# A routed layer's second half reordered over four matmul banks, and its last scatters set off by counts taken from the data

## The chip, the cores and the metric

The kernel runs on one core of a Trainium2 chip. The metric is the device time of one execution in microseconds (us), and lower is better. Engines are named as in the profile: PE (TensorE), DVE (VectorE), ACT (ScalarE), POOL (GpSimd) and SP (SyncE). PEld is PE's weight load, and an engine's name with a q is its sequencer.

## What is computed

Cut to what matters here (B = 4 batches, 512 tokens each, width 256, 8 experts):

```python
x = x + tanh(g_xattn) * attention(layernorm(x), ctx)          # autocorrelation attention
h = layernorm(x)
probs = softmax(h @ router_w.T + router_b)                    # 8 experts
top1, weight = argmax(probs), max(probs)
y = (h @ expert_w[top1].T + expert_b[top1]) * weight
out = x + tanh(g_ffn) * y
```

Each token goes through one expert, the one with the largest probability. Which one depends on the data.

## The kernel before

The first part (up to about 127 us of the profile) is the attention. It works batch by batch with matrix products against Fourier tables. The routed layer runs in two rounds: round 0 has batches 0 and 1, round 1 has batches 2 and 3. A round has 1,024 tokens, which are 8 blocks of 128 (TILES).

One round goes like this. `turn_tokens` transposes the tokens on PE, and `logits` gives the router's scores. DVE's `router` makes a mask of chosen experts, and PE's `ranks` counts with it. DVE's `slots` turns the counts into each token's place in an order sorted by expert. POOL's `scatter` writes 8 blocks of token rows to that place in DRAM (`sorted_x`), and SP reads them back in four loads of two sorted blocks each (`xs`, semaphores `xs_in`). A sorted block can hold tokens of several experts, so the work is cut into 15 pieces (PIECES), each one expert on one block. DVE's `pieces` works out which expert and which block each piece has and writes it as integers; PE, ACT and DVE each load 15 of them into registers (one register load each and round).

Then, in pairs of pieces k = 0 to 7: ACT normalises two blocks (`blocks_norm`), PE transposes them into a PSUM bank (`turn_blocks`), ACT copies them out (`blocks_out`), ACT copies each piece's block to a small ring (`pieces_out`), PE multiplies it with its expert's weights (`experts`), and DVE multiplies the product with the token's share and adds it onto the block's rows (`pieces_final`, which counts `final_ok`). DVE's `shares` makes the weights of a round ahead of its first product. A piece's share is zero for tokens of other experts. Last, POOL's `finish_blocks` scatters each block's rows from SBUF to their place in the output, one indirect DMA for each block.

In the kernel before, `turn_blocks` has one bank (bank 0) and `experts` two (1 and 7), so a third pair waits for DVE to have used the first. The register loads stand at the head of each round on PE and ACT. Block n is scattered when n + 8 pieces are final, which is enough for any data:

```python
for n in blocks:
    wait(pool, "final_ok", r, n + E)
```

`hold_clock` is two matmuls of zeros with 512 columns each, which write nothing that is read. The order of work on each engine is written out by hand at the end of each engine's block, and each engine runs its list in order.

Of the kernel before, what the change touches and what calls it, by code (L numbers as in the profile page):

```python
# [25 lines left out]
P = 128  # L26
B, L, D = 4, 512, 256
# [46 lines left out]
ONCE = """table_in small_in rest_in wq_in wk_in wvo_in inv_in cnt_in pick_in ew_in gate_ok token_ok tables_in scattered0 scattered1 out_done tables_ok whi_ok wlo_ok pick_ok  # L74
    ebhi_ok eblo_ok ebpart_ok eb_ok zero_ok dc_ok bo_ok mean_done rw_ok""".split()

# [48 lines left out]
def build(nc, x, ctx, wqk, wvo, ew, fwd_table, inv_table, small_in, counts, head_pick, sort_tables, out):  # L125

    es = ExitStack()
    with es:  # L128
# [16 lines left out]
        odd_ps = [bank[3], bank[5]] * 2  # L145
        block_ps = bank[0]
        expert_ps = [bank[1], bank[7]]

# [90 lines left out]
        whose_int = sb("whose_int", [P, 2, 16], U32)  # L239
        half_int = sb("half_int", [P, 2, 16], U32)  # L240
        row_int = sb("row_int", [P, 2, 16], U32)
        early = sb("early", [P, TILES * WIDE])
# [74 lines left out]
        def _(pool):  # L317
# [43 lines left out]
            def finish_blocks(r, blocks):  # L361

                for n in blocks:
# [3 lines left out]
                                            rows[:, 0:D], None).then_inc(s["out_done"], 16)  # L367

            pool.memset(zero[:, :], 0.0).then_inc(s["zero_ok"], 1)
            weights_low(0)  # L370
# [20 lines left out]
            finish_blocks(0, range(TILES))  # L391
            finish_blocks(1, range(TILES))

        @block.scalar
        def _(act):
# [120 lines left out]
            def blocks_out(r, k):  # L516
                wait(act, "q_done", B - 1)
                wait(act, "sum_done", B - 1)
                wait(act, "block_turned", r, k + 1)
                act.copy(halves[r][:, 2 * k * D:2 * (k + 1) * D], block_ps[:, :]).then_inc(s["bt_ok"], 1)  # L520

# [69 lines left out]
            tokens_out(2)  # L591
            log_root(2, "var2_ok", "ln2_ok", "rs2_ok")
            tokens_out(3)
            log_root(3, "var2_ok", "ln2_ok", "rs2_ok")
            router(1)
            for r in range(2):
                blocks_norm(r, 0)
                blocks_norm(r, 1)
                half = blocks_of_pieces(r)
                for k in range(PAIRS):  # L600
                    if k < TURNS:
                        blocks_out(r, k)
                    pieces_out(r, k, half)
                    if k + 2 < TURNS:
                        blocks_norm(r, k + 2)

        @block.vector
        def _(dve):
# [230 lines left out]
            def pieces(r):  # L839

                def square(t, axis):
# [50 lines left out]
            def pieces_final(r, k, rows):  # L892
                wait(dve, "block_done", r, k + 1)
                wait(dve, "share_ok", r)
                for n in range(2 * k, min(2 * k + 2, PIECES)):
                    row = xs[r][:, bass.ds(rows[n], 1)].rearrange("p a w -> p (a w)")[:, 0:D]
                    wait(dve, "final_ok", r, n)
                    dve.scalar_tensor_tensor(row, expert_ps[k % 2][:, n % 2 * D:n % 2 * D + D], share[:, r, n:n + 1], row,  # L898
                                             ALU.mult, ALU.add).then_inc(s["final_ok"], 1)
# [71 lines left out]
        def _(pe):  # L971
# [190 lines left out]
            def turn_blocks(r, k):  # L1162

                wait(pe, "n_ok", B - 1, 3)
                wait(pe, "bt_ok", r, k)
                wait(pe, "norm_ok", r, 2 * k + 2)
                for h in range(2 * C):
                    mm = nc.tensor.transpose(block_ps[:, h * P:(h + 1) * P], normed[k][:, h * P:(h + 1) * P], idn)  # L1168
                mm.then_inc(s["block_turned"], 1)

            def experts(r, k, whose):

                if r == 0 and k < 2:
                    wait(pe, "n_ok", B - 1) if k == 0 else wait(pe, "wflo_ok", 1)
                else:
                    wait(pe, "final_ok", r, 2 * (k - 1)) if k >= 2 else wait(pe, "final_ok", r - 1, (PIECES - 1, PIECES)[k])
                pe.wait_ge(s["ew_in"], 16)
                pe.wait_ge(s["eb_ok"], 1)
                w = ew_raw[:, :, :].rearrange("p k (e d) -> p (k e) d", d=D)
                for n in range(2 * k, min(2 * k + 2, PIECES)):  # L1180
                    ps = expert_ps[k % 2][:, n % 2 * D:n % 2 * D + D]
                    matmul(ps, owner[:, r, n:n + 1].to_broadcast([P, P]), eb_sb[:, :], start=True, stop=False)  # L1182
# [63 lines left out]
            back_to_time(3)  # L1246
            logits(2)
            turn_tokens(3)
            logits(3)
            hold_clock(bank[0], 2)  # L1250
            ranks(1)
            hold_clock(bank[0], 2)
            for r in range(2):
                whose = experts_of_pieces(r)
                turn_blocks(r, 0)
                for k in range(PAIRS):
                    if k + 1 < TURNS:
                        turn_blocks(r, k + 1)
                    experts(r, k, whose)

# [56 lines left out]
```

## Time and profile before

| | us |
|---|---|
| median of 3 executions (lowest to highest) | 186.81 (185.61 to 188.4) |
| the profiled execution's own time | 187.45 |
| its span, first to last instruction | 185.6 |
| PE busy, of the span | 169.6 |
| POOL's last scatter starts | 181.63 |

The span is the time from the first to the last instruction of one profiled execution. The execution's own time is 1.85 us more. All positions below count from the start of the span.

### The profile page before, as it was taken

To read this page: it belongs to the slowest core of one execution; us is meant where nothing else is said; L and a number is where in the kernel's file an instruction comes from. 1 tells how busy PE (TensorE), PEld (TensorE's weight loads), DVE (VectorE), ACT (ScalarE), POOL (GpSimd) and SP (SyncE) were. 2 spreads that over 40 slices of the span, in tenths; PEclk is the share of its full clock that TensorE was granted. 3 is DMA by queue.
4 is the path that set the end of the run, shared out by engine and by line. 5 is a ranking of instruction groups with operands and counts; after the bars stand their busy time and mean duration, and the time that the engine had idled before them with its cause. 6 is when DMAs were issued, how large, how long until landed. Compare 5 with 4: busy or idle time off the path is not lost. (4 is left out here: it accounts for less than half of the span.)

```text
span 185.6 us, 2736 instructions
## 1 busy us (share of the span) xinstructions
PE 169.6 (91%) x856; PEld 134.4 (72%) x856; DVE 124.9 (67%) x367; ACT 72.9 (39%) x168; POOL 66.0 (36%) x63
## 2 busy tenths in 40 slices
PE   7989999999999999999999999895998999699930
PEld 7968676878856764877778888675955788588820
DVE  0699798998468976607779929998658445344530
ACT  2155784651717430333033211130343844595300
POOL 0027009074040622980003001378004756720672
PEclk9999999999999999999999879999559999999995
DMA  5998996000000000000000000023440326510131
GB/s 192 292 376 262 330 339 267 0 0 4 2 0 0 0 4 0 2 0 0 4 0 0 0 0 4 0 88 115 141 119 29 112 96 180 218 61 4 57 113 57
DMA packets 9374, 16.07 MB, mean 87 GB/s; under 512 B 944, under 2 KB 7344, under 8 KB 9104
## 3 DMA queue, kind: packets, MB, share of 16 engines
q1 hardware_dynamic: 7824, 11.66, 19.1%
q0 software_dynamic: 1536, 4.24, 6.3%
q8 instruction: 7, 0.11, 0.3%
q14 instruction: 7, 0.06, 0.1%
HBM read 11.66 MB, written 4.24 MB: 86 GB/s over the span
## 5 line engine op out<-in xcount | busy, mean ns | idle before, releaser
L1185 PE MATMUL bank<-ew_raw,k_sb 128*128 x120 | 29.9, 380 | 0.0
L353 POOL DMA_INDIRECT sorted_x<-x_rows,index x16 | 15.6, 973 | 18.8 <-DVE index L837 14.5
L1185 PEld LDWEIGHTS bank<-ew_raw,k_sb 128*128 128x128 f32 x120 | 20.5, 189 | 2.4
L340 POOL TENSOR_TENSOR vprod<-cc 128x512 f32<-128x512 f32 x4 | 6.5, 1621 | 34.4 <-DVE cc L661 34.4
L1106 PE MATMUL bank<-w_raw,vprod 128*128 128x256 f32 x64 | 16.6, 415 | 0.5 <-POOL vprod L342 0.5
L330 POOL TENSOR_TENSOR prod<-m 128x512 f32<-128x512 f32 x4 | 6.8, 1708 | 26.2 <-DVE m L661 26.2
L1106 PEld LDWEIGHTS bank<-w_raw,vprod 128*128 128x128 f32 x64 | 12.8, 207 | 3.4 <-POOL vprod L342 0.9
L1117 PE MATMUL bank<-ctx_sb,inv 128*128 128x256 f32 x64 | 14.8, 382 | 0.0
L1038 PE MATMUL bank<-x_f,w_raw 128*128 128x512 f32 x32 | 14.4, 592 | 0.0
L1182 PE MATMUL bank<-eb_sb,owner 128*128 128x256 f32 x30 | 13.4, 448 | 0.3 <-DVE early L898 0.3
L1117 PEld LDWEIGHTS bank<-ctx_sb,inv 128*128 128x128 f32 x64 | 11.8, 190 | 1.5
L898 DVE SCALAR_TENSOR_TENSOR v_sb<-bank,share,v_sb 128x256 f32 x15 | 7.3, 484 | 8.2 <-PE bank L1185 6.6
L611 DVE BATCH_NORM_STATS2 stats<-x_rows 128x6 f32<-128x256 f32 x32 | 11.2, 410 | 1.8 <-DMA x_rows<-x_dram 1.7
L366 POOL DMA_INDIRECT out_dram<-v_sb x8 | 7.7, 961 | 10.8 <-DVE v_sb L898 9.9
L898 DVE SCALAR_TENSOR_TENSOR early<-bank,share,early 128x256 f32 x15 | 7.3, 484 | 6.2 <-PE bank L1185 4.5
L348 POOL TENSOR_TENSOR x_rows<-x_rows,small 128x1024 f32<-128x1024 f32 x4 | 8.7, 2188 | 7.6 <-DVE xc L271 7.6
L998 PE MATMUL bank<-c_hi,w_hi 128*128 128x512 f32 x32 | 11.2, 426 | 0.2 <-ACT c_hi L426 0.2
L470 ACT COPY ctx_sb<-bank 128x512 f32<-128x512 f32 x8 | 4.7, 582 | 16.4 <-PE bank L1106 16.4
L1003 PE MATMUL bank<-c_lo,w_hi 128*128 128x512 f32 x32 | 10.2, 396 | 0.5 <-DVE c_lo L653 0.5
L1038 PEld LDWEIGHTS bank<-x_f,w_raw 128*128 128x128 f32 x32 | 6.0, 189 | 6.0 <-issue 5.7
L1000 PE MATMUL bank<-c_hi,w_lo 128*128 128x512 f32 x32 | 10.0, 393 | 0.0
L1140 PEld LDWEIGHTS bank<-rw_sb,xc 128*128 128x128 f32 x64 | 9.5, 229 | 0.6 <-issue 0.4
(184 smaller groups left out, 369.3 us busy)
## 6 DMA issues: line engine op xcount, KB each, us to landing
ctx_sb<-ctx_dram SPq DMA_DIRECT2D x4, 512.0 KB, 6.1
x_rows<-x_dram SPq DMA_DIRECT2D x4, 512.0 KB, 8.6
ew_raw<-ew_dram SPq DMA_DIRECT2D x1, 2048.0 KB, 11.3
early<-sorted_x SPq DMA_DIRECT2D x4, 261.0 KB, 3.7
v_sb<-sorted_x SPq DMA_DIRECT2D x4, 261.0 KB, 4.3
inv<-inv_table_dram SPq DMA_DIRECT2D x1, 1024.0 KB, 7.3
w_raw<-wqk_dram SPq DMA_DIRECT2D x2, 256.0 KB, 6.5
w_raw<-wvo_dram SPq DMA_DIRECT2D x1, 512.0 KB, 9.0
```

The lines of the kernel that those rows point to most:

```text
L353: pool.indirect_dma_start(sorted_x[r], bass.IndirectOffsetOnAxis(index[:, r, t:t + 1], 0), x_rows[:, 2 * r + t // S, t % S], None).then_in ...
L611: dve.bn_stats(stats[:, t], src(t)).then_inc(s[stats_ok], 1)
L898: dve.scalar_tensor_tensor(row, expert_ps[k % 2][:, n % 2 * D:n % 2 * D + D], share[:, r, n:n + 1], row, ALU.mult, ALU.add).then_inc(s["fi ...
L998: matmul(ps[:, :], w_hi[:, n, c, cols], hi[:, c], start=(c == 0), stop=False)
L1000: matmul(ps[:, :], w_lo[:, n, c, cols], hi[:, c], start=False, stop=False)
L1003: mm = matmul(ps[:, :], w_hi[:, n, c, cols], lo[:, c], start=False, stop=(c == C - 1))
L1038: mm = matmul(q_ps[m][:, :], w_raw[:, 0, c, m * P:(m + 1) * P], x_f[:, b % 2, c], start=(c == 0), stop=(c == C - 1))
L1106: mm = matmul(ps, vprod[:, b % 2, c, g].rearrange("p r j -> p (r j)"), w_raw[:, 3, c], start=(c == 0), stop=(c == C - 1))
L1117: mm = matmul(ps[:, n * D:(n + 1) * D], inv[:, g, n * P:(n + 1) * P], y_sb[:, b % 2, g], start=(g == 2 * h), stop=(g == 2 * h + 1))
L1140: mm = matmul(logit_ps[:, col:col + E], t_sb[b % 2][:, c, t * P:(t + 1) * P], rw_sb[:, c], start=(c == 0), stop=(c == C - 1))
L1182: matmul(ps, owner[:, r, n:n + 1].to_broadcast([P, P]), eb_sb[:, :], start=True, stop=False)
L1185: mm = matmul(ps, piece_x[:, n % 4, c], w[:, bass.ds(whose[n] + c * E, 1)].rearrange("p a d -> p (a d)"), start=False, stop=(c == C - 1))
```

## The change

The diff holds more than the wait for counts. Beside the kernel before, it changes these things:

- `experts` uses four banks (1, 7, 2, 3) and `turn_blocks` two (0, 4), with new waits to match.
- On PE a `hold_clock` is added between `logits(2)` and `turn_tokens(3)`. Round 0's register load moves from behind the `hold_clock` after `ranks(1)` to behind `logits(3)`. Round 1's load and its first `turn_blocks` move ahead of round 0's last `experts`.
- On ACT round 0's register load moves ahead of `tokens_out(3)`, round 0's first `blocks_norm` ahead of `router(1)`, and round 1's load and first two `blocks_norm` into round 0's last pairs. On DVE round 1's register load moves into round 0, behind pair 4.
- DVE gets three small instructions (`last_pieces`), which give for each block the number of final pieces, round 0's 15 included, after which it is complete.
- In round 1 POOL loads these 8 numbers into registers, one load each. For each block it then waits on the register in a one-column addition (`passed_on`) that stands ahead of the scatter.

```diff
-        block_ps = bank[0]
-        expert_ps = [bank[1], bank[7]]
+        block_ps = [bank[0], bank[4]]
+        expert_ps = [bank[1], bank[7], bank[2], bank[3]]
...
+            def finish_by_counts(blocks):
+
+                pool.wait_ge(s["last_ok"], 1)
+                last = [pool.value_load(last_int[0:1, n:n + 1], min_val=PIECES + n + 1, max_val=PIECES + n + E) for n in blocks]
+                for n in blocks:
+                    pool.wait_ge(s["final_ok"], last[n])
+                    pool.tensor_tensor(passed_on[:, n:n + 1], zero[:, 0:1], zero[:, 1:2], ALU.add)
+                    rows = xs[1][:, n]
+                    pool.indirect_dma_start(out, bass.IndirectOffsetOnAxis(rows[:, TOKEN:EXPERT].bitcast(U32), 0),
+                                            rows[:, 0:D], None).then_inc(s["out_done"], 16)
...
-            finish_blocks(1, range(TILES))
+            finish_by_counts(range(TILES))
...
+            first = blocks_of_pieces(0)
             tokens_out(3)
             log_root(3, "var2_ok", "ln2_ok", "rs2_ok")
+            blocks_norm(0, 0)
             router(1)
-            for r in range(2):
-                blocks_norm(r, 0)
-                blocks_norm(r, 1)
-                half = blocks_of_pieces(r)
-                for k in range(PAIRS):
-                    if k < TURNS:
-                        blocks_out(r, k)
-                    pieces_out(r, k, half)
-                    if k + 2 < TURNS:
-                        blocks_norm(r, k + 2)
+            blocks_norm(0, 1)
+            for k in range(TURNS):
+                blocks_out(0, k)
+                pieces_out(0, k, first)
+                if k + 2 < TURNS:
+                    blocks_norm(0, k + 2)
+            pieces_out(0, 4, first)
+            second = blocks_of_pieces(1)
+            pieces_out(0, 5, first)
+            pieces_out(0, 6, first)
+            blocks_norm(1, 0)
+            pieces_out(0, 7, first)
+            blocks_norm(1, 1)
...
+            def last_pieces():
+
+                wait(dve, "expert_ok", 1, 4)
+                dve.tensor_tensor(past[:, :, :], where[:, :].unsqueeze(1).to_broadcast([P, TILES, PIECES]),
+                                  table["place"].unsqueeze(2).to_broadcast([P, TILES, PIECES]), ALU.is_le).then_inc(s["past_ok"], 1)
+                dve.wait_ge(s["past_ok"], 1)
+                dve.tensor_reduce(past_sum[:, :], past[:, :, :], AX_X, ALU.add).then_inc(s["pastsum_ok"], 1)
+                dve.wait_ge(s["pastsum_ok"], 1)
+                dve.tensor_scalar(last_int[:, :], past_sum[:, :], float(PIECES), None, ALU.add).then_inc(s["last_ok"], 1)
...
+            last_pieces()
             first = rows_of_pieces(0)
             shares(0)
             for k in range(PAIRS):
                 pieces_final(0, k, first)
-            second = rows_of_pieces(1)
+                if k == 4:
+                    second = rows_of_pieces(1)
...
-                wait(pe, "n_ok", B - 1, 3)
-                wait(pe, "bt_ok", r, k)
+                if r == 0 and k < 2:
+                    wait(pe, "n_ok", B - 1, 3) if k == 0 else wait(pe, "t_ok", B - 1, 1)
+                else:
+                    wait(pe, "bt_ok", r, k - 1)
...
-                if r == 0 and k < 2:
-                    wait(pe, "n_ok", B - 1) if k == 0 else wait(pe, "wflo_ok", 1)
+                if k >= 4:
+                    wait(pe, "final_ok", r, 2 * (k - 3))
+                elif r == 1:
+                    wait(pe, "final_ok", 0, min(2 * (k + 5), PIECES))
+                elif k == 0:
+                    wait(pe, "n_ok", B - 1)
+                elif k == 1:
+                    wait(pe, "wflo_ok", 1)
                 else:
-                    wait(pe, "final_ok", r, 2 * (k - 1)) if k >= 2 else wait(pe, "final_ok", r - 1, (PIECES - 1, PIECES)[k])
+                    wait(pe, "t_ok", 2, k - 1)
...
             logits(2)
+            hold_clock(bank[0], 2)
             turn_tokens(3)
             logits(3)
+            first = experts_of_pieces(0)
             hold_clock(bank[0], 2)
             ranks(1)
             hold_clock(bank[0], 2)
-            for r in range(2):
-                whose = experts_of_pieces(r)
-                turn_blocks(r, 0)
-                for k in range(PAIRS):
-                    if k + 1 < TURNS:
-                        turn_blocks(r, k + 1)
-                    experts(r, k, whose)
+            turn_blocks(0, 0)
+            for k in range(PAIRS - 1):
+                if k + 1 < TURNS:
+                    turn_blocks(0, k + 1)
+                experts(0, k, first)
+            second = experts_of_pieces(1)
+            turn_blocks(1, 0)
+            experts(0, PAIRS - 1, first)
+            for k in range(PAIRS):
+                if k + 1 < TURNS:
+                    turn_blocks(1, k + 1)
+                experts(1, k, second)
```

## Rows read from the trace of the kernel before

**Rows 1.** The page: slices of the span (PE's granted clock), in tenths.

```profile
PEclk9999999999999999999999879999559999999995
```

**Rows 2.** The chain that ended last: start us, length us, what.

```profile
181.63 0.96 POOL out_dram L366
```

**Rows 3.** Timeline of the tail, DVE and POOL: start, us, instruction, idle before.

```profile
171.32 1.11 DVE L898 SCALAR_TENSOR_TENSOR v_sb<-bank,share,v_sb 128x256 f32 x2 [0.85 <-PE bank L1185]
...
172.71 0.96 POOL L366 DMA_INDIRECT out_dram<-v_sb  x1 [8.62 <-DVE v_sb L898]
...
173.28 1.11 DVE L898 SCALAR_TENSOR_TENSOR v_sb<-bank,share,v_sb 128x256 f32 x2 [0.85 <-PE bank L1185]
...
178.55 0.48 DVE L898 SCALAR_TENSOR_TENSOR v_sb<-bank,share,v_sb 128x256 f32 x1 [0.24 <-DVE v_sb L898]
...
181.63 0.96 POOL L366 DMA_INDIRECT out_dram<-v_sb  x1 [0.30 <-issue]
```

**Rows 4.** Timeline of PE, 120 to 142 us.

```profile
125.95 1.85 PE L1140 MATMUL bank<-rw_sb,xc 128*128 128x8 f32 x16
129.79 1.97 PE L1126 MATMUL bank<-small,x_rows 128*128 128x128 f32 x8 [1.99 <-DVE x_rows L765]
131.74 3.56 PE L1140 MATMUL bank<-rw_sb,xc 128*128 128x8 f32 x16
135.15 3.76 PE L983 MATMUL bank<-fwd,zero 128*128 128x512 f32 x4
138.71 0.54 PE L1149 MATMUL bank<-tables,zero 128*128 128x72 f32 x2
...
139.41 1.96 PE L983 MATMUL bank<-fwd,zero 128*128 128x512 f32 x4
```

**Rows 5.** Stretches of that time: busy times, then PEclk, DMA share, GB/s.

```profile
127.80:129.80 2.00, 0.01 (x1) 0.02 (x1) 1.97 (x4) 0.00 (x0) 1.70 (x2) 0.83 0.39 134
129.80:135.10 5.30, 5.30 (x24) 4.94 (x25) 3.19 (x14) 1.58 (x4) 0.21 (x1) 0.50 0.50 141
```

**Rows 6.** Timeline of DVE and ACT around the second router.

```profile
133.54 0.17 DVE L628 SCALAR_TENSOR_TENSOR x_rows<-mv,x_rows 128x4 f32<-128x4 f32 x1
...
135.34 0.23 DVE L784 TENSOR_TENSOR lg<-bank,x_rows 128x64 f32<-128x64 f32 x1 [1.63 <-PE bank L1140]
...
136.53 2.06 ACT L513 ACTIVATE m<-early 128x256 f32<-128x256 f32 x4
...
139.66 0.23 DVE L824 COPY rank_sb<-bank 128x72 f32<-128x72 f32 x1 [1.71 <-PE bank L1152]
```

**Rows 7.** Register loads, of 15 values each, by line: ns min/median/max, first and last start.

```profile
L1158 PEldq TENSOR_LOAD <-whose_int x2: 1770/1840/1909, 137.2 to 158.2; - x2
```

```profile
L524 ACTq TENSOR_LOAD <-half_int x2: 1624/1626/1627, 136.6 to 157.5; - x2
```

**Rows 8.** Timeline of PE in the two rounds of pieces.

```profile
148.46 0.39 PE L1182 MATMUL bank<-eb_sb,owner 128*128 128x256 f32 x1 [0.27 <-DVE early L898]
...
160.26 0.63 PE L1168 MATMUL bank<-small,m 128*128 128x128 f32 x4 [0.75 <-issue]
...
161.69 0.63 PE L1168 MATMUL bank<-small,m 128*128 128x128 f32 x4 [0.80 <-issue]
162.05 0.19 PEld L1182 LDWEIGHTS bank<-eb_sb,owner 128*128 128x128 f32 x1
```

**Rows 9.** The loads of sorted blocks: issue on SP, and time to landing.

```profile
131.66 1.92 SPq L313 DMA_DIRECT2D early<-sorted_x  x4
...
153.63 1.90 SPq L313 DMA_DIRECT2D v_sb<-sorted_x  x4
```

```profile
DMA to landing us min/median/max: 2.7/3.7/5.5
```

**Rows 10.** A small addition on POOL, and POOL's sequencer at the end, by line.

```profile
L333 POOL TENSOR_TENSOR prod<-m,q_dc x4: 206/402/547, 32.0 to 76.7; 128x4 f32<-128x4 f32 x4
```

```profile
L128 POOLq DRAIN  x1: 6324/6324/6324, 179.1 to 179.1; - x1
```

More of the change, by code:

```diff
@@ L240, in build @@
         half_int = sb("half_int", [P, 2, 16], U32)
+        past = sb("past", [P, TILES, PIECES])
+        past_sum = sb("past_sum", [P, TILES])
+        last_int = sb("last_int", [P, TILES], U32)
+        passed_on = sb("passed_on", [P, TILES])
         row_int = sb("row_int", [P, 2, 16], U32)
@@ L519, in blocks_out @@
                 wait(act, "block_turned", r, k + 1)
-                act.copy(halves[r][:, 2 * k * D:2 * (k + 1) * D], block_ps[:, :]).then_inc(s["bt_ok"], 1)
+                act.copy(halves[r][:, 2 * k * D:2 * (k + 1) * D], block_ps[k % 2][:, :]).then_inc(s["bt_ok"], 1)
             def blocks_of_pieces(r):
@@ L592, in _ @@
             log_root(2, "var2_ok", "ln2_ok", "rs2_ok")
+            first = blocks_of_pieces(0)
             tokens_out(3)
             log_root(3, "var2_ok", "ln2_ok", "rs2_ok")
+            blocks_norm(0, 0)
             router(1)
-            for r in range(2):
-                blocks_norm(r, 0)
-                blocks_norm(r, 1)
-                half = blocks_of_pieces(r)
-                for k in range(PAIRS):
-                    if k < TURNS:
-                        blocks_out(r, k)
-                    pieces_out(r, k, half)
-                    if k + 2 < TURNS:
-                        blocks_norm(r, k + 2)
+            blocks_norm(0, 1)
[12 more added lines that the diff above has]
+            for k in range(PAIRS):
+                if k < TURNS:
+                    blocks_out(1, k)
+                pieces_out(1, k, second)
+                if k + 2 < TURNS:
+                    blocks_norm(1, k + 2)
         @block.vector
@@ L897, in pieces_final @@
                     wait(dve, "final_ok", r, n)
-                    dve.scalar_tensor_tensor(row, expert_ps[k % 2][:, n % 2 * D:n % 2 * D + D], share[:, r, n:n + 1], row,
+                    dve.scalar_tensor_tensor(row, expert_ps[k % 4][:, n % 2 * D:n % 2 * D + D], share[:, r, n:n + 1], row,
                                              ALU.mult, ALU.add).then_inc(s["final_ok"], 1)
@@ L1162, in turn_blocks @@
             def turn_blocks(r, k):
-                wait(pe, "n_ok", B - 1, 3)
-                wait(pe, "bt_ok", r, k)
+                if r == 0 and k < 2:
+                    wait(pe, "n_ok", B - 1, 3) if k == 0 else wait(pe, "t_ok", B - 1, 1)
+                else:
+                    wait(pe, "bt_ok", r, k - 1)
                 wait(pe, "norm_ok", r, 2 * k + 2)
                 for h in range(2 * C):
-                    mm = nc.tensor.transpose(block_ps[:, h * P:(h + 1) * P], normed[k][:, h * P:(h + 1) * P], idn)
+                    mm = nc.tensor.transpose(block_ps[k % 2][:, h * P:(h + 1) * P], normed[k][:, h * P:(h + 1) * P], idn)
                 mm.then_inc(s["block_turned"], 1)
             def experts(r, k, whose):
-                if r == 0 and k < 2:
-                    wait(pe, "n_ok", B - 1) if k == 0 else wait(pe, "wflo_ok", 1)
+                if k >= 4:
[6 more added lines that the diff above has]
+                    wait(pe, "wflo_ok", 1)
                 else:
-                    wait(pe, "final_ok", r, 2 * (k - 1)) if k >= 2 else wait(pe, "final_ok", r - 1, (PIECES - 1, PIECES)[k])
+                    wait(pe, "t_ok", 2, k - 1)
                 pe.wait_ge(s["ew_in"], 16)
@@ L1252, in _ @@
             hold_clock(bank[0], 2)
-            for r in range(2):
-                whose = experts_of_pieces(r)
-                turn_blocks(r, 0)
-                for k in range(PAIRS):
-                    if k + 1 < TURNS:
-                        turn_blocks(r, k + 1)
-                    experts(r, k, whose)
+            turn_blocks(0, 0)
[6 more added lines that the diff above has]
+            experts(0, PAIRS - 1, first)
+            for k in range(PAIRS):
+                if k + 1 < TURNS:
+                    turn_blocks(1, k + 1)
+                experts(1, k, second)
 _INS = ("x", "ctx", "wqk", "wvo", "ew", "fwd_table", "inv_table", "small_in", "counts", "head_pick", "sort_tables")
```

4 lines of the change are left out of this document (2 added, 2 removed).

## The prediction, as it was made before the result was known

> **What bounds the kernel now.** I read the chain that ended last first. It closes with POOL's output scatters [rows 2], so the end is set by what feeds POOL and by POOL's own pace. The timeline of the tail shows both. DVE's last product is final at 178.55 + 0.48 = 179.03, and the last scatter starts 2.6 us later, at 181.63; it ends at 182.59 and the span 3.0 us after that. The first of these eight starts 0.28 us after the eighth piece (171.32 + 1.11 = 172.43), and from there they go at 0.96 + 0.30 = about 1.27 us each: 172.71 + 7 x 1.27 = 181.6 [rows 3]. Second comes PE, which feeds DVE. It stands still little in the pieces: 0.27 us for a bank at 148.46, and 0.75 and 0.80 us at the change of rounds [rows 8]. Third I looked at why the pieces start so late, with the slices of the granted clock, of which two stand at half [rows 1]. PE has nothing to do for 1.99 us ahead of `turn_tokens(3)`; the mean clock of that stretch is 0.83, and then 0.50, the lower level of 1.2 GHz, until past 138.9 [rows 4, 5]. At that level 16 router products take 3.56 us (1.85 before) and a `hold_clock` 3.76 us (1.96 after), and that `hold_clock` keeps `ranks(1)` waiting until 138.71.
>
> **The part before the pieces.** The new `hold_clock` fits the idle time: router products of batch 2 end at 127.8, 1.96 us more is 129.8, and the transposes started at 129.79 [rows 4]. If the clock then stays at 2.4 GHz, `logits(3)` ends near 133.2: transposes at half their 1.97 us, a copy on ACT, and 1.85 us of products. DVE's `router(1)` needs the roots too, which are ready at 133.54 + 0.17, so it starts near 133.8 instead of 135.34 [rows 6], and its mask is ready near 135.6. PE now has its register load there. A load of 15 values takes its sequencer 1.77 to 1.91 us [rows 7]. From the last dispatch near 132.9 it ends near 134.7, then comes the `hold_clock` of 1.96 us, so `ranks(1)` starts near 136.7 and its counts reach DVE near 137.5, where the trace has 139.66 [rows 6]. ACT's new order puts two normalisations (half of 2.06 us) ahead of the exponential that DVE's `probabilities` waits for, and they wait for the first sorted load, issued at 131.7. At the median landing of 3.7 us [rows 9] this is 135.4 + 1.0 + four small instructions (the exponential, three on DVE) of 0.23 us and gaps like those of [rows 6], 1.0 together = 137.4, just beside PE's path; at the slowest landing, 5.5 us, it would cost 1.8 us, at the quickest nothing. Gain in the start: 139.66 - 137.5 = 2.1 us. The round 1 scatters to `sorted_x`, SP's loads and the first `turn_blocks` all follow from these counts and move with them.
>
> **Banks and order in the pieces.** Four banks take away the waits of the third pair for DVE. DVE's first finals start with the shares; counting the 0.27 us idle and what PE loses around it, about 0.5 us of the stretch 143.0 to 148.46 goes, and then ACT's copies set the pace, whose work is not changed. At the change of rounds PE lost 160.26 - 0.75 = 159.5 to 162.05, 2.5 us, of which the two transposes are 0.63 us each. Now the load's 0.75 us stays (it only stands one pair earlier), the first transpose follows it, and the last product of round 0 covers ACT's copy in place of the 0.80 us idle. I take 0.5 us net, since ACT must still normalise, copy out and copy a piece before the first product. Together 1.0 us, so the finals of round 1 come 2.1 + 1.0 = 3.1 us earlier. The cover for round 1 is the sorted load: issued at 153.63 - 2.1 = 151.5, first landing 154.2 (2.7 us) to 157.0 (5.5 us) [rows 9], against PE's wish to transpose near 156.5 after 1.0 us of normalising. It holds at the median (155.2 + 1.1 = 156.3); at the slowest it costs 1.6 us.
>
> **DVE's additions.** `last_pieces` is two instructions on 120 elements and one on 8; where 64 elements take 0.23 us [rows 6] I estimate 0.3 each, 0.9 us, ahead of the register load, `shares(0)` and the first final. What hides it: with four banks PE needs the first finals only at pair 4, some 4 us later than before. Without the extra banks it would cost its 0.9 us in full. Round 1's register load on DVE sits among finals that leave 0.85 us idle in each pair [rows 3], and is caught up in two pairs. PE then waits for nothing of it, since the banks that it wants are three pairs back.
>
> **POOL's additions.** The eight register loads are the operation that the trace does not show on POOL, nor with one value. Above, each costs what ACT's load of 15 values does, 1.63 us; below, a fifteenth of it, 0.11 us [rows 7]. So all eight cost 0.9 to 13.0 us. They are queued behind the waits of round 0's scatters and ahead of all of round 1's. POOL's sequencer runs ahead of its engine: it is past the last wait at 179.1 [rows 10], while its engine still starts a scatter at 181.63 [rows 3]. So the loads begin with round 0's last final, near 159.0, beside the scatters that still run. I take 0.3 us each, nearer the low end, because 15 values in 1.63 us leave little room for a large fixed part. The Trainium skill, page "DMA: Bandwidth & Descriptors", section "Latency and other measured facts", gives a floor of about 600 ns for a `tensor_load`; by that the eight would take an estimated 4.8 us, no trace here shows a single-value load, and the sum below would be the same.
>
> Each scatter's period c grows by the small addition that carries the register wait. Its nearest row is an addition of 128 x 4, 0.21 to 0.55 us, median 0.40 [rows 10]. Below, it vanishes in the 0.30 us gap that stands between scatters anyway: c = 1.27. Above, c = 0.96 + 0.30 + 0.40 + 0.30 = 1.96. I take the middle, 1.6.
>
> **What the counts release.** From the reference on its inputs (seed 0), round 1 has 69, 32, 31, 245, 51, 40, 402 and 154 tokens for experts 0 to 7, so blocks 0 to 7 are complete after 3, 5, 7, 10, 11, 12, 14 and 15 pieces, instead of 8 to 15. The trace has the tenth final at 173.28 + 1.11 = 174.39; less 3.1 this is 171.3. Blocks 3 to 7 then take POOL five periods: 171.3 + 0.1 + 5 x 1.6 = 179.4. The other blocks ask for less: final 15 comes at 175.9, and 175.9 + 1.6 = 177.5; block 0's chain, from the loads' end at 159.0 + 2.4 = 161.4, is over in time. So the last scatter ends at 179.4 where it ended at 182.59: **3.2 us less**. Two things are to be seen here. With the old rule in the new order, the eighth final at 172.43 - 3.1 = 169.3 would give 169.3 + 0.3 + 7 x 1.27 + 0.96 = 179.4, the same, so I expect the counts themselves to be worth nothing: they start POOL earlier, and then the data (five blocks complete within the last six pieces) and the longer period take it back. And the loads cost nothing as long as 159.0 + 8f + 8 x 1.6 stays below 179.4, that is, up to f = 0.95 us each.
>
> The sum against the profiled execution: its own time 187.45 - 3.2 = 184.25. That execution lies 0.64 us above the median of 186.81, so against the median I say 183.6. Two per cent, 3.7 us, is about what a measurement of this kernel can tell from no change, and the forecast is just inside it. At c = 1.27 the last scatter ends at 171.4 + 6.35 = 177.8, 4.8 us less (182.0); at c = 1.96 at 181.2, 1.4 us less (185.4).
>
> **Rival A: the clock falls all the same.** The trace has it fall in an idle stretch behind 1.85 us of router products of 8 columns each. The new order has the same sight a little later: after `logits(3)` PE idles from 133.2 to 134.7 for its register load. Then that `hold_clock` runs at 3.76 us again, `ranks(1)` starts where it did, and only the 1.0 us of the pieces stays: 171.3 + 2.1 = 173.4, + 8.1 = 181.5, 1.1 us less, **185.7**. For it speaks the length, 1.5 against 1.99 us; against it that dense products now stand ahead of the transposes and the idle stretch is shorter. The Trainium skill, page "TensorE: Matmul & The Clock Gate", section "Part 4: PE-mode transpose", says that transposes do not count as PE being busy; by that rule the 1.2 us of `turn_tokens(3)` would not help to hold the clock and this rival gains, and the trace so far neither confirms nor denies it.
>
> **Rival B: POOL's register loads become the bound.** At 1.63 us each they end at 159.0 + 13.0 = 172.0, and eight periods of 1.6 follow: 184.8, **2.2 us more than before, 189.0**. It decides from f = (182.6 - 159.0 - 12.8) / 8 = 1.35 us upward. For it: a load is a round trip on the sequencer, and eight are made one by one. Against it: 15 values go in 1.63 us. With c = 1.96 as well it would be 5 us more, over 2% slower.
>
> **Rival C: the small addition is hidden** in the gap between scatters, and the time is 182.0, as worked out above; its chance is part of the forecast's.
>
> **How the numbers follow.** Forecast with its spread of c (182.0 to 185.4): 0.60. Rival A: 0.26. Rival B: 0.10. The rest, sorted loads late or a gain beyond the low end: 0.04. More than 2% faster is under 183.1; that takes c below about 1.5, a little over half of the forecast's chance: 0.36. Slower by over 2% needs loads and period both near their upper ends: 0.05. Within 2%: 0.59. The range runs from the forecast's low end with 0.4 us of scatter between executions, 181.6, to past rival A with a long period, 187.2, and leaves out B.
>
> **What the profile of the changed kernel would show.** Granted clock 1.00 from 127.8 to 140 (A: a stretch at 0.50, and a `hold_clock` of 3.76 us). The copy of the ranks at 137.5. Eight register loads on POOL's sequencer between 159 and 162, well under 0.95 us each. Idle time on PE at the change of rounds under 1 us besides the load. Round 1 scatters that start near the third final, about 164, stand apart at first, and go at about 1.6 us from the tenth final on; the last starts near 178.4. The prediction is wrong if POOL's loads are long, if the small addition takes much more than 0.4 us, or if PE's round 1 waits for the sorted load.

## The result and the profile after

The changed kernel takes 179.44 us (median of 4 executions, 179.28 to 180.25), beside 187.61 us (4 executions, 185.61 to 188.81) of the kernel before on the same chip. The ratio is 0.9645, with a 95% interval of 0.9573 to 0.9717. It is faster, by more than was forecast: 183.6 us and a range down to 181.6 were said. Timed again later (`a_again` below, beside 17 executions of the kernel before), the ratio is 0.971, 0.965 to 0.9771. Ratios leave out executions that ran in a slower state.

The span fell from 185.6 to 177.6 us, 8.0 us. Not all of this is the change. The two traces differ by 2.4 us before either kernel has come to anything that the diff touches: the first `ranks` starts at 112.41 in the trace before and at 110.04 in the one after. Of that, 0.7 us is there by 58 us, and 1.7 us comes from a stretch at the lower clock near 107 us, seen in this row of the kernel before (busy times of PE, PEld, DVE, ACT and POOL, then the granted clock):

```profile
105.00:110.00 5.00, 5.00 (x26) 4.32 (x23) 1.89 (x14) 1.97 (x5) 0.00 (x0) 0.66 0.00 0
```

So all comparisons below count from the start of the first `ranks`, called R0. From there the last scatter starts 69.22 us later in the trace before and 63.55 us later after: 5.67 us are the change's. They fall into three parts, which answer to three steps of the prediction. ("Final" means that DVE has added a piece's product onto its rows.)

| us from R0 | before | after | difference |
|---|---|---|---|
| first `turn_blocks` of round 0 | 28.80 | 26.86 | 1.94 |
| last product final | 66.62 | 62.26 | 4.36, so 2.42 within the pieces |
| last scatter starts | 69.22 | 63.55 | 5.67, so 1.31 behind the last final |

**The start.** The slices of the granted clock of the changed kernel, then its PE timeline from the added hold on (to be read against [rows 1, 4]):

```profile
PEclk9999999999999999999999999999996999999995
```

```profile
123.58 1.85 PE L1178 MATMUL bank<-rw_sb,xc 128*128 128x8 f32 x16
125.28 1.96 PE L1021 MATMUL bank<-fwd,zero 128*128 128x512 f32 x4
127.42 1.32 PE L1164 MATMUL bank<-small,x_rows 128*128 128x128 f32 x8 [0.17 <-DVE x_rows L791]
128.92 1.92 PE L1178 MATMUL bank<-rw_sb,xc 128*128 128x8 f32 x16 [0.18 <-ACT xc L492]
131.26 2.55 PE L1021 MATMUL bank<-fwd,zero 128*128 128x512 f32 x4 [0.42 <-issue]
133.61 0.54 PE L1187 MATMUL bank<-tables,zero 128*128 128x72 f32 x2
...
134.32 2.74 PE L1021 MATMUL bank<-fwd,zero 128*128 128x512 f32 x4
136.90 1.04 PE L1208 MATMUL bank<-small,m 128*128 128x128 f32 x8
```

The stretches of that time in the changed kernel:

```profile
127.00:130.00 3.00, 2.64 (x19) 1.95 (x19) 2.90 (x11) 1.17 (x2) 0.64 (x1) 1.00 0.23 79
130.00:132.00 2.00, 1.58 (x10) 1.24 (x10) 1.21 (x8) 0.41 (x2) 0.00 (x0) 1.00 0.77 203
132.00:134.00 2.00, 2.00 (x6) 0.87 (x5) 1.53 (x9) 1.52 (x4) 0.00 (x0) 0.62 0.95 314
134.00:136.00 2.00, 2.00 (x12) 1.14 (x11) 1.69 (x8) 0.70 (x2) 0.00 (x0) 0.53 0.05 18
136.00:138.00 2.00, 2.00 (x12) 1.29 (x10) 1.76 (x10) 0.39 (x1) 1.12 (x2) 1.00 0.00 0
```

The idle 1.99 us are gone, and transposes and router products run at 2.4 GHz. The clock still falls, to 0.50 in the middle of the following hold, but for 3.4 us (132.5 to 135.9) in place of some 10 [rows 5]. The two holds take 2.55 and 2.74 us where 1.96 is the time at full clock.

**The tail.** DVE and POOL at the end of the changed kernel, to be read against [rows 3]:

```profile
166.54 1.11 DVE L934 SCALAR_TENSOR_TENSOR v_sb<-bank,share,v_sb 128x256 f32 x2 [0.85 <-PE bank L1231]
...
167.74 0.18 POOL L379 TENSOR_TENSOR passed_on<-zero 128x1 f32<-128x1 f32 x1 [1.26 <-DVE v_sb L934]
...
168.08 0.99 POOL L381 DMA_INDIRECT out_dram<-v_sb  x1 [0.15 <-issue]
...
169.10 0.20 POOL L379 TENSOR_TENSOR passed_on<-zero 128x1 f32<-128x1 f32 x1
...
169.46 0.99 POOL L381 DMA_INDIRECT out_dram<-v_sb  x1 [0.16 <-issue]
...
171.82 0.48 DVE L934 SCALAR_TENSOR_TENSOR v_sb<-bank,share,v_sb 128x256 f32 x1 [0.24 <-DVE v_sb L934]
...
173.59 0.98 POOL L381 DMA_INDIRECT out_dram<-v_sb  x1 [0.16 <-issue]
```

The tenth product is final at 166.54 + 1.11 = 167.65. From there five scatters go at 1.38 us each (169.46 - 168.08), and the last ends at 174.57. The chain that ended last shows the same five, without a wait for DVE between them:

```profile
168.08 0.99 POOL out_dram L381
169.46 0.99 POOL out_dram L381
170.84 0.98 POOL out_dram L381
172.21 0.98 POOL out_dram L381
173.59 0.98 POOL out_dram L381
```

The register loads of POOL and PE in the changed kernel, by line (ns min/median/max, first and last start), which answer to [rows 7]:

```profile
L376 POOLq TENSOR_LOAD <-last_int x8: 283/341/747, 156.0 to 160.8; - x8
L376 POOLq FUSED_REGOPS  x8: 147/147/170, 156.8 to 161.1; - x8
L376 POOLq SEQ_ASSERT  x8: 18/18/28, 157.0 to 161.3; - x8
```

```profile
L1196 PEldq TENSOR_LOAD <-whose_int x2: 1777/1967/2157, 129.4 to 151.0; - x2
```

### The profile page after: what moved, and what is told of

Its sections match the earlier page's. It is cut to its first block, busy times and chain, and to the rows that moved or that the text cites. A ratio compares the mean times of both kernels' runs of the same rounds, so it can differ in the third digit from the quotient of the medians.

```text
span 177.6 us, 2779 instructions
## 1 busy us (share of the span) xinstructions
PE 166.2 (94%) x860; PEld 131.4 (74%) x860; DVE 125.0 (70%) x370; ACT 72.9 (41%) x168; POOL 67.4 (38%) x71
## 4 chain that ended last, share of the span: by engine, by line
PE 45%; DVE 10%; POOL 3%; issue 3%; ACT 1%; POOLq 0%; DVEq 0%; ACTq 0%
PE bank L1231 12%; PE bank L1144 5%; PE bank L1155 4%; PE bank L1178 3%; PE bank L1021 3%; POOL out_dram L381 3%; PE bank L1076 2%; PE bank L1036 2%; PE bank L1097 2%; PE bank L1208 2%; PE bank L1228 2%; PE bank L1038 2%; PE bank L1041 2%; PE bank L1164 2%; PE bank L1129 2%
## 5 line engine op out<-in xcount | busy, mean ns | idle before, releaser
L1144 PE MATMUL bank<-w_raw,vprod 128*128 128x256 f32 x64 | 15.0, 385 | 0.6 <-POOL vprod L346 0.6
L1144 PEld LDWEIGHTS bank<-w_raw,vprod 128*128 128x128 f32 x64 | 11.8, 190 | 3.0 <-POOL vprod L346 1.0
L370 POOL DMA_INDIRECT out_dram<-early x8 | 7.7, 959 | 5.5 <-DVE early L934 4.5
L324 POOL TENSOR_TENSOR w_lo<-w_raw,w_hi 128x512 fp32r<-128x512 f32 x2 | 4.7, 2362 | 12.3 <-ACT w_hi L428 12.3
```

Of the source, the lines that this page charges most:

```text
L1144: mm = matmul(ps, vprod[:, b % 2, c, g].rearrange("p r j -> p (r j)"), w_raw[:, 3, c], start=(c == 0), stop=(c == C - 1))
```

## The experiments

Each was timed beside the kernel before on the same chip, and each trace was read from R0 on. `a_again`, `e5_two_small`, `e6_loads_twice` and `e7_banks_only` ran on one chip and the others on a second, so each ratio compares like with like, and medians across the two groups are compared only roughly. "Pieces" is the time from the first `turn_blocks` to the last final, "tail" that from the last final to the last scatter's start.

| kernel | median us | ratio to before (95%) | first `turn_blocks` from R0 | pieces | tail |
|---|---|---|---|---|---|
| before | 185.4 (23 executions) | 1 | 28.80 | 37.82 | 2.60 |
| changed (`a_again`) | 180.19 | 0.971 (0.965 to 0.9771) | 26.69 | 35.38 | 1.29 |
| `e1_hold_only` | 182.26 | 0.9817 (0.9764 to 0.987) | 25.54 | 37.82 | 2.59 |
| `e4_no_hold` | 181.49 | 0.9751 (0.9705 to 0.9798) | 28.42 | 35.38 | 1.30 |
| `e7_banks_only` | 184.06 | 0.9928 (0.9888 to 0.9968) | 27.99 | 36.37 | 2.60 |
| `e3_two_banks` | 180.32 | 0.9711 (0.9653 to 0.977) | 25.57 | 37.02 | 1.29 |
| `e9_load_early` | 185.19 | 0.9993 (0.9947 to 1.004) | 28.80 | 37.04 | 2.57 |
| `e2_old_finish` | 180.47 | 0.9702 (0.9646 to 0.9758) | 26.84 | 35.36 | 2.60 |
| `e5_two_small` | 180.21 | 0.9709 (0.9656 to 0.9761) | 25.54 | 35.38 | 1.99 |
| `e6_loads_twice` | 181.89 | 0.981 (0.9759 to 0.9861) | 26.81 | 35.36 | 3.57 |
| `e8_hold_split` | 181.34 | 0.9673 (0.9577 to 0.9768) | 25.56 | 35.37 | 1.30 |
| `e10_split_const` | 179.44 | 0.9583 (0.9504 to 0.9661) | 25.55 | 35.38 | 1.21 |

The ratios of `e8_hold_split` and `e10_split_const` rest on two and three executions (see there). The last two columns repeat to 0.05 us between kernels that share the code, `b_again` excepted, so they tell apart what the medians can't. The column before them depends on the clock: 25.5 where it never falls, 26.7 to 26.9 where it falls in the hold, 28.0 to 28.8 without the added hold.

**The changed kernel again** (`a_again`, no edit).

> The changed kernel once more, unchanged, so that its time stands beside the runs of this batch: 179 to 180.3 us, and a trace whose part up to the first ranks (near 110 us) agrees with the earlier one within 0.5 us. It also shows whether the stretch at half clock, 132.5 to 135.9 in the first trace, stands at the same place in another execution.

It came at 180.19 us, with single executions of 178.61 to 181.25, so a little more spread than expected. Their mean granted clocks go with the times: 0.993 for 178.61, 0.984 for 179.48 and 180.02, 0.969 for 181.21. Pieces and tail are those of the first trace. The half-speed stretch is there again, but a little earlier: the hold ahead of the ranks takes 3.43 us and the one behind them 1.96, where the first trace has 2.55 and 2.74. In the traces of `e3_two_banks` and `e5_two_small`, which are the changed kernel up to there, it is absent.

**The kernel before again** (`b_again`, no edit).

> The kernel before once more, unchanged, with a profile. Theory (in the first profiled execution the half-speed stretch near 106 to 109 us was an accident of that execution): the part up to the first ranks ends near 110.2 as in every other kernel, not at 112.4, and the span is 183 to 184 us; the stretch after the idle 2 us ahead of turn_tokens(3) is there again, and from the first turn_blocks to the last final it takes 37.8 us. Rival (it belongs to the kernel before): it is there again.

Its R0 is at 110.50, so the 112.41 of the first trace is no property of the code. But neither is it rare: `e9_load_early`, which is the same kernel up to there, has R0 at 112.50. The executions of `b_again` stand in groups by clock (184.22 us at 0.975; six from 185.2 to 185.7 at 0.957 to 0.959; five from 187.2 to 189.4 at 0.943 to 0.952). The profiled one has a span of 185.4 us, not 183 to 184. The half-speed stretch behind the idle time ahead of `turn_tokens(3)` is there again, as expected. In the pieces it shows 39.75 us and not the expected 37.8, and the clock stands at half a second time, behind the two idle stretches of PE at the change of rounds (0.96 and 0.80 us here; the clock is 0.50 from 161 to 164). `e1_hold_only`, which has the same pieces without such a fall, shows 37.82. That the idle stretches brought the second fall about is not shown, and nothing below rests on this trace's pieces.

**The hold alone** (`e1_hold_only`, on the kernel before), **and the changed kernel without it** (`e4_no_hold`).

```diff
             logits(2)
+            hold_clock(bank[0], 2)
             turn_tokens(3)
```

> The kernel before with one edit, the added hold_clock between logits(2) and turn_tokens(3). Theory (each part worth its own term): the start of the pieces comes 2 us earlier (transposes, router products and the hold ahead of the ranks at 2.4 GHz), and everything behind moves with it: 1.5 to 2.5 us less than before. Rival (the clock falls anyway a little later, as it does in the changed kernel at 132.5): the half-speed stretch is 3 us instead of 10, and the gain is 1 to 1.5 us. Rival (the gain of the start is only a shift of where PE waits): 0 to 0.5 us.

> The changed kernel without the added hold_clock between logits(2) and turn_tokens(3). Theory (the hold is worth its own 1.5 to 2.5 us): that much slower than the changed kernel, with a stretch at 0.50 of about 10 us from about 127 on. Rival (the hold does little, since the clock falls at 132.5 in the changed kernel too): 0 to 1 us slower.

Alone the hold takes the median from 185.9 us in its batch to 182.26, 3.65 us, which is more than any of the theories gave. In its trace the pieces start 28.80 - 25.54 = 3.26 us earlier, and pieces and tail are those of before, so the start moves the end one for one. The traces without the added hold range from 27.99 to 28.80, so by them the hold is worth 2.5 to 3.3 us. PE of this kernel:

```profile
131.06 1.96 PE L983 MATMUL bank<-fwd,zero 128*128 128x512 f32 x4
133.63 0.44 PE L1149 MATMUL bank<-tables,zero 128*128 128x72 f32 x2 [0.61 <-DVE tables L800]
```

Here the clock never falls, and the ranks wait for DVE's mask, no longer for the hold. In the changed kernel the hold is worth 28.42 - 26.86 = 1.56 us in the traces, and about 1.3 to 2 us in the medians, which were taken on two chips. It is less where the clock still falls in the following hold; where it doesn't (`e3_two_banks`, `e5_two_small`), 28.42 - 25.54 = 2.9 us.

**Banks without order** (`e7_banks_only`, on the kernel before) **and order without banks** (`e3_two_banks`, on the changed kernel). The core of the second:

```diff
-        expert_ps = [bank[1], bank[7], bank[2], bank[3]]
+        expert_ps = [bank[1], bank[7]]
```

> The kernel before with the four expert banks and two transpose banks and their waits, but the old order, register loads, finish and no added hold. Theory (banks let PE's sequencer run ahead, which hides its register load): PE's idle 0.75 and 0.80 us at the change of rounds go, and 0.5 us in round 0: finals 1.0 to 2.5 us earlier, but the old register load of DVE and the shares of round 1 behind the last final of round 0 may take some back. Rival (banks are worth only the 0.5 us in round 0): 0.3 to 0.7 us faster than before.

> The changed kernel with two expert banks (1 and 7) and the old waits of experts, all else as changed. Theory (four banks let PE's sequencer run ahead, which is what hides the register load of round 1 and the transposes at the change of rounds): with two banks PE's sequencer again waits for a final until just before the load, PE stands still 0.7 us there and more for the finals 14 and 15 that round 1's first two pairs then want (these follow DVE's own register load): last final 2 to 4 us later than in the changed kernel. Rival (the order alone does it, the load is hidden because it stands a pair earlier): last final at most 0.7 us later.

Banks alone shorten the pieces by 37.82 - 36.37 = 1.45 us, order alone by 0.80, both by 2.44. Where it happens is seen from the starts of the bias products (the first matmul of each piece):

| us | before | banks alone | order alone | both |
|---|---|---|---|---|
| first `turn_blocks` to piece 4 of round 0 | 7.25 | 6.73 | 8.22 | 6.73 |
| from there to the second piece of round 1 | 14.62 | 13.69 | 12.82 | 12.69 |

In round 0 the banks save 0.52 us against before. The new order with two banks loses 0.97 us there, since its third pair waits for DVE:

```profile
144.31 0.39 PE L1222 MATMUL bank<-eb_sb,owner 128*128 128x256 f32 x1 [1.24 <-DVE early L934]
```

Most of that loss is `last_pieces`. In the changed kernel DVE has it between the last instruction of `pieces` and the register load, and its first share starts 0.87 us later than without it (`e2_old_finish`); in both traces the last instruction of `pieces` starts at 138.46. First the changed kernel, then `e2_old_finish`:

```profile
139.28 0.17 DVE L905 TENSOR_SCALAR last_int<-past_sum 128x8 uint32<-128x8 f32 x1
141.43 0.37 DVE L914 TENSOR_TENSOR match<-early,mark 128x120 f32<-128x120 f32 x1 [1.98 <-issue]
```

```profile
140.56 0.37 DVE L914 TENSOR_TENSOR match<-early,mark 128x120 f32<-128x120 f32 x1 [1.79 <-issue]
```

So the prediction's term holds: `last_pieces` costs its 0.9 us without the extra banks and nothing with them.

At the change of rounds the order alone saves 1.80 us, the banks alone 0.93, both together 1.93. In part both do the same work: with the order in place the banks add only 0.13. The theory for `e7_banks_only` came out: the finals come 1.45 us earlier, and its trace has neither the 0.75 nor the 0.80 us of [rows 8]. A wait for ACT's copy has come in their place:

```profile
155.78 1.05 PE L1170 MATMUL bank<-small,m 128*128 128x128 f32 x8
156.58 0.36 PE L1190 MATMUL bank<-eb_sb,owner 128*128 128x256 f32 x1
157.80 1.13 PE L1193 MATMUL bank<-ew_raw,k_sb 128*128 x4 [0.85 <-ACT k_sb L538]
```

The theory for `e3_two_banks`, that without four banks the load would be bare again and the last final 2 to 4 us late, is false: PE's matmuls show no idle time at the change. The rival's limit of 0.7 us doesn't hold either (1.64 us), for the reason in round 0. The medians don't show the banks' share: 180.32 us with two banks, in whose trace the clock didn't fall, and 180.19 with four.

**The load alone** (`e9_load_early`, on the kernel before).

```diff
+                    if r == 0 and k == PAIRS - 1:
+                        second = experts_of_pieces(1)
                     experts(r, k, whose)
```

> The kernel before with one edit on PE alone: round 1's register load stands ahead of round 0's last experts (one piece), behind a full pair, and nothing else moves. Theory (PE's sequencer runs ahead of the array by what is queued; behind a pair of pieces, 1.96 us of work, the 1.8 us load is hidden, behind a single piece it is not): PE's idle 0.75 us ahead of round 1's first turn_blocks falls to 0 to 0.2, and from the first turn_blocks to the last final it takes 37.1 instead of 37.8 us. Rival (the load is hidden only because with four banks PE waits for nothing): the idle time stays or moves ahead of the last piece.

The pieces take 37.04 instead of 37.82 us. PE's two transposes at the change of rounds:

```profile
159.59 0.60 PE L1168 MATMUL bank<-small,m 128*128 128x128 f32 x4
160.98 0.63 PE L1168 MATMUL bank<-small,m 128*128 128x128 f32 x4 [0.80 <-issue]
```

The first one has no idle time ahead of it any more, the second keeps its 0.80 us, which is ACT's copy out of the one bank. [Rows 8] have 0.75 and 0.80. The last piece itself starts about 0.2 us late (1.19 us behind the one before it, where 0.98 is the rule). So where a load is hidden depends on how far ahead of the matmuls PE's sequencer is when it starts. The traces give that lead, from the start of round 1's load to the end of the matmuls already handed on:

| | load starts | matmuls ahead of it end | lead | seen of the load |
|---|---|---|---|---|
| before | 158.2 | 159.51 | 1.3 us | 0.75 us idle |
| `e9_load_early` | 156.6 | 158.64 | 2.0 | about 0.2 us |
| `e7_banks_only` | 153.9 | 155.95 | 2.1 | nothing |
| `e3_two_banks` | 152.3 | 154.40 | 2.1 | about 0.1 us |
| changed | 151.0 | 153.70 | 2.7 | nothing |

The load takes 1.7 to 2.2 us in these traces. In `e7_banks_only` it stands where it stood before, behind the last piece alone, and is hidden all the same: with two banks the sequencer must wait for the twelfth final (at 157.83 in the trace before) ahead of that piece, with four banks it asks for the eighth. Place and banks are two ways to the same lead. The other 1.0 us of the order's 1.8 comes from ACT's earlier normalisations and the product that now covers the 0.80 us; these two were not tried apart. By the times the edit can't be told from nothing (0.9993).

**The old finish in the new order** (`e2_old_finish`).

```diff
-            finish_by_counts(range(TILES))
+            finish_blocks(1, range(TILES))
...
-            last_pieces()
             first = rows_of_pieces(0)
```

> The changed kernel with the old finish: round 1's scatters wait for n + 8 pieces, no last_pieces on DVE, no register loads and no small additions on POOL. Theory from the trace of the changed kernel: its eighth final is at 165.7, so eight periods of 1.27 give a last scatter that starts at 174.8 where the changed kernel has 173.6: 1.2 us more than the changed kernel. Rival (the prediction's: counts are worth nothing): within 0.3 us of it. Rival (last_pieces and the loads cost something elsewhere): faster than the changed kernel.

The tail is 2.60 instead of 1.29 us: the counts save 1.3 us in the trace. Last rows of POOL of this kernel:

```profile
165.71 0.96 POOL L370 DMA_INDIRECT out_dram<-v_sb  x1 [6.48 <-DVE v_sb L934]
...
174.64 0.96 POOL L370 DMA_INDIRECT out_dram<-v_sb  x1 [0.30 <-issue]
```

Eight go at 1.27 us from the eighth final on. The medians, 180.47 against 179.44 and 180.19, agree in sign and are too near to measure it. With four banks `last_pieces` on DVE costs nothing: the pieces take 35.36 us without and 35.38 with it.

**The small addition twice** (`e5_two_small`).

```diff
                     pool.tensor_tensor(passed_on[:, n:n + 1], zero[:, 0:1], zero[:, 1:2], ALU.add)
+                    pool.tensor_tensor(passed_on2[:, n:n + 1], zero[:, 0:1], zero[:, 1:2], ALU.add)
```

> The changed kernel with the small one-column addition of POOL made twice ahead of each of round 1's scatters (the second has no wait). Theory: five blocks are bound by POOL's period after the tenth final, so each addition of 0.2 us and its gap lengthens the period of 1.38 us by 0.22 to 0.3 us: last scatter 1.1 to 1.5 us later. Rival (the period is set by the gap of the DMA issue, and small additions hide in it): 0 to 0.3 us.

Between the two: the tail grows by 0.70 us, 0.14 for each of five periods. POOL of this kernel:

```profile
169.54 0.20 POOL L380 TENSOR_TENSOR passed_on<-zero 128x1 f32<-128x1 f32 x1
169.68 0.19 POOL L381 TENSOR_TENSOR passed_on<-zero 128x1 f32<-128x1 f32 x1
170.04 0.98 POOL L383 DMA_INDIRECT out_dram<-v_sb  x1 [0.16 <-issue]
```

The rows of 0.20 us start 0.14 us apart, and a scatter behind one has a gap of 0.16 instead of the 0.30 us behind another scatter. The first addition had added 0.11 us (1.38 against 1.27).

**The loads twice** (`e6_loads_twice`).

```diff
                 last = [pool.value_load(last_int[0:1, n:n + 1], ...) for n in blocks]
+                last = [pool.value_load(last_int[0:1, n:n + 1], ...) for n in blocks]
```

> The changed kernel with the eight register loads on POOL made twice (the first eight values are not used). In the changed kernel the eight take from 156.0 to 161.3, 0.66 us each with the checks behind them. Theory (the loads are hidden up to a limit): sixteen end at 166.6, and eight periods of 1.38 follow, 177.6 against 174.6: 3 us slower. Rival (the start of the scatters does not matter, the finals bind all of them): 0 to 0.5 us slower.

Nearer the theory than the rival: the tail is 3.57 us, 2.28 more, and the median 1.7 us above `a_again`. POOL's first round 1 scatter:

```profile
165.65 0.19 POOL L380 TENSOR_TENSOR passed_on<-zero 128x1 f32<-128x1 f32 x1 [6.17 <-DVE v_sb L935]
```

The sixteen loads end at 165.5, not 166.6, since the second eight take 0.54 us each, and eight periods of 1.38 us follow. In the changed kernel eight loads end at 161.3 and the first scatter's addition starts at 161.37, while its three pieces were final at 160.21 + 0.48 = 160.7; that late start is made good by the wait for the tenth final.

**The hold split** (`e8_hold_split`), **and with it a constant wait for the last block** (`e10_split_const`).

```diff
             turn_tokens(3)
+            hold_clock(bank[0], 1)
             logits(3)
             first = experts_of_pieces(0)
-            hold_clock(bank[0], 2)
+            hold_clock(bank[0], 1)
```

```diff
                 for n in blocks:
+                    if n == TILES - 1:
+                        wait(pool, "final_ok", 1)
+                    else:
...
```

The second edit also leaves out the eighth register load.

> The changed kernel with one of the two matmuls of the hold behind logits(3) moved ahead of logits(3). Theory (in the changed kernel the clock still falls in some executions behind the stretch of transposes and 8-column products, for want of dense work in it): no stretch at half clock, ranks start 0.2 us later than in the undisturbed executions but 1 us earlier than in the others; median 0.5 to 1.3 us below the changed kernel's and the spread between executions smaller. Rival (it only delays the router): 0.3 us slower.

> The split hold and, for the last block, a wait for the constant 15 pieces without a register and without the small addition (its count is 15 for any data). Theory: the last period is 1.27 instead of 1.38 us, 0.1 us less than the split hold alone, too little to be told by the times but seen in the trace (last scatter 1.18 us behind the last final instead of 1.29). Rival: no gain, if the DMA's own gap grows from 0.16 to 0.30 us where no addition stands ahead of it.

In the profiled executions the clock doesn't fall and the spans are the shortest of all, 176.2 and 176.0 us. But the executions lie in two groups: 178.06 and 178.64 us at a clock of 0.997, and four from 180.8 to 182.5 at 0.968 to 0.976. The spread is larger than the changed kernel's, not smaller, and the median 181.34 is no better. Both the theory's gain and its smaller spread failed to come. Since the traces of `e3_two_banks` and `e5_two_small` have no half-speed stretch either, without the split, it is not shown that the split does anything to the clock. `e10_split_const` has three executions near 178.0 and three from 180.8 to 182.7. The ratios in the table, 0.9673 and 0.9583, rest on the two and the three near 178; by the medians of all executions neither is better than the changed kernel (181.34 and 179.44 against 179.44 and 180.19), so I don't call them faster. The constant wait itself takes 0.09 us off the tail, as expected.

## Why the prediction was wrong

**The start** was right in its mechanism and near in size: 2.1 us were said for the copy of the ranks and for all that follows. The router began 1.51 us earlier from R0, as said (135.34 to 133.8). The copy of the ranks came 2.7 us earlier, since the step "from the last dispatch near 132.9 it ends near 134.7" failed: PE's load started at 129.4, beside router products that still ran, and left 0.42 us idle instead of 1.5. ACT's two normalisations stand just beside that path, as said: DVE waits 0.30 us for the exponential behind them, and is free at 134.47, when the ranks end. Then the fall of the clock, in the hold behind the ranks (2.74 us for 1.96), took 0.8 us back, so that the pieces start 1.94 us earlier. That 2.1 and 1.94 agree is luck in part: two misses of 0.6 and 0.8 us stand against each other. Rival A had this fall, with a wrong consequence: 3.4 us at half clock and a loss of some 1.3 us (26.86 against 25.54), not all of the 2.1. The profile was to show a clock of 1.00 from 127.8 to 140; it did so only in some executions.

**The pieces** are the term that was mis-sized: 1.0 us said, 2.42 measured. The start of round 0 was right (0.5 said, 0.52 measured). The failed step is the change of rounds, "now the load's 0.75 us stays" and "I take 0.5 us net": 1.93 us were saved there. The load doesn't stay. Behind a full pair, or with four banks, the sequencer is far enough ahead to hide it (`e9_load_early`, `e7_banks_only`), which is worth some 0.8 us, and the rest of the order, with ACT's work moved into round 0's last pairs, is worth 1.0 us more. Both this and the start's failure have one cause, that I let a register load begin when PE's array is done, when it begins once the sequencer has handed on what stands ahead of it.

**POOL's period** is the second mis-sized term: c = 1.6 us said, 1.38 measured. The nearest row was one of 128 x 4 with 0.40 us; the addition of one column takes 0.18 to 0.21 us, and the scatter behind it has a gap of 0.16 instead of 0.30. With the prediction's own formula, tenth final + 5c, 0.22 us less each is 1.1 us. The conclusion "the counts themselves are worth nothing" hung on it and is false: they save 1.3 us (`e2_old_finish`). That the old rule gives eight periods from the eighth final, and the counts five from the tenth, was right; at c of about 1.6 they would be equal, and one more addition of 0.14 us each leaves 0.6 us (`e5_two_small`).

**Rival B** did not come: the loads took 0.66 us each with the checks behind them (0.34 the load itself, median), where 0.3 was taken and 0.95 was the limit: a miss by a factor of two that cost nothing, since the tenth final came later. Its mechanism is real (`e6_loads_twice`). The Trainium skill's floor of about 600 ns for a `tensor_load` ("DMA: Bandwidth & Descriptors", "Latency and other measured facts") is above the median here, 0.34 us, and below the longest, 0.75, so the trace does not bear it out as a floor; as in the forecast, the sum doesn't hang on it.

**The sum.** 4.36 + 1.31 = 5.67 us against 3.2: by terms, 1.94 for 2.1, 2.42 for 1.0 and 1.31 for 0.1. That is 3.0% of the time, and the ratio of `a_again` is 2.9% below 1. The 8.0 us between the two spans have some 2.4 us more, which come from how executions of the same code differ and not from the change.

## What to carry to other kernels

Cost a register load from where the sequencer stands, not from where the array stands: see that the sequencer is as far ahead of the array as the load takes (here 1.8 us for 15 values), by the load's place or by waits that don't hold the sequencer back, and it costs 0.2 us or nothing. A wait made finer by data pays off only if it doesn't lengthen the period of the engine that waits; here the break-even was about 1.6 us a scatter against 1.27. And before two traces are compared, take a point ahead of the change and count from there.

## What the runs showed of the hardware that was not expected

- Two matmuls of zeros in an idle gap of 2 us took 3.65 us off the median by themselves (`e1_hold_only`, ratio 0.9817, 0.9764 to 0.987).
- Executions of one kernel fall into groups by mean granted clock: `b_again` at 0.975, 0.958 and about 0.949 with 184.2, about 185.4 and about 187.5 us. A half-speed stretch near 107 us comes in some executions of the same code and not in others: R0 is at 112.41 and 112.50 where it is there, and at 109.84 to 110.52 in the other twelve traces.
- A register load on POOL takes 0.28 to 0.75 us for one value, and one of 15 values on PE, ACT or DVE 1.4 to 2.3 us (all traces; `L376`, `L1196` and [rows 7]).
- A small addition of 0.20 us on POOL adds less than its length to the period of the scatters: 0.11 us the first and 0.14 us the second, since a scatter behind one starts after a gap of 0.16 us instead of 0.30.
